# A recommendation tower: one table of 1250 rows moves from gathers to one-hot lookups

## The diff under test

Table 25, with 1250 rows, joins the looked-up tables: it is held as ten chunks of 125 rows where the others have eight. Gathers per tile go from 19 to 18, in five chunks as before (the last has two tables, not three). Lookups per pair of tiles go from 7 to 8, the eighth with 20 matmuls and ten one-hot comparisons. It falls into the last segment of the odd tile, which had no lookup. Sizes and offsets that were the same for all tables are now per table.

```
-SMALL = (10, 13, 17, 19, 21, 23, 24)
+SMALL = (10, 13, 17, 19, 21, 23, 24, 25)
+SMALL_ROWS = (1000,) * 7 + (1250,)
-CH = ROWS // CP
+CH = tuple(r // CP for r in SMALL_ROWS)
+CH_AT = tuple(sum(CH[:k]) for k in range(len(CH)))
+MAX_CH = max(CH)
...
-        onehot = [sb(f"onehot{i}", [CP, CH, BS], F32R) for i in range(2)]
+        onehot = [sb(f"onehot{i}", [CP, MAX_CH, BS], F32R) for i in range(2)]
...
         def raw_table(k):
-            at = (2 + k % RAW // 2) * FT + k % 2 * CH * D
-            return feats[0:CP, at:at + CH * D]
+            at = (2 + k % RAW // 2) * FT + k % 2 * (FT // 2)
+            return feats[0:CP, at:at + CH[k] * D]
...
-            gp.iota(row_no_i[:, :], pattern=[[1, CH]], base=0, channel_multiplier=CH).then_inc(row_no_made, 1)
+            for h in sorted(set(CH)):
+                gp.iota(row_no_i[:, row_nos_at(h):row_nos_at(h) + h], pattern=[[1, h]], base=0, channel_multiplier=h)\
+                    .then_inc(row_no_made, 1)
...
-                for c in range(CH):
-                    made = nc.vector.tensor_scalar(onehot[v % 2][:, c, :], wanted[v % WANTED][0:CP, :],
+                h = CH[v % NS]
+                for c in range(row_nos_at(h), row_nos_at(h) + h):
+                    made = nc.vector.tensor_scalar(onehot[v % 2][:, c - row_nos_at(h), :], wanted[v % WANTED][0:CP, :],
                                                    row_no[:, c:c + 1], None, ALU.is_equal)
...
-                nc.vector.tensor_tensor(table_lo[:, k, :], raw_table(k), table_hi[:, k, :].bitcast(F32),
+                nc.vector.tensor_tensor(part_of(table_lo, k), raw_table(k), part_of(table_hi, k).bitcast(F32),
                                         ALU.subtract).then_inc(lo_ready, 1)
...
-                for c in range(CH):
+                for c in range(CH[k]):
                     for part in (table_hi, table_lo):
-                        last = nc.tensor.matmul(look[:, 0:BS], part[:, k, c * D:(c + 1) * D], onehot[v % 2][:, c, :],
-                                                start=(c == 0 and part is table_hi),
-                                                stop=(c == CH - 1 and part is table_lo))
+                        last = nc.tensor.matmul(look[:, 0:BS], part_of(part, k)[:, c * D:(c + 1) * D],
+                                                onehot[v % 2][:, c, :], start=(c == 0 and part is table_hi),
+                                                stop=(c == CH[k] - 1 and part is table_lo))
```

More of the change, by code:

```diff
@@ L20 @@
 N_TABLES = 26
-SMALL = (10, 13, 17, 19, 21, 23, 24)
+SMALL = (10, 13, 17, 19, 21, 23, 24, 25)
+SMALL_ROWS = (1000,) * 7 + (1250,)
 LARGE = tuple(f for f in range(N_TABLES) if f not in SMALL)
-ROWS = 1000
 CP = 125
-CH = ROWS // CP
+CH = tuple(r // CP for r in SMALL_ROWS)
+CH_AT = tuple(sum(CH[:k]) for k in range(len(CH)))
+MAX_CH = max(CH)
 NS, NG = len(SMALL), len(LARGE)
@@ L88, in tower_program @@
         feats = sb("feats", [P, FEAT_TILES * FT])
-        onehot = [sb(f"onehot{i}", [CP, CH, BS], F32R) for i in range(2)]
-        table_hi = sb("table_hi", [CP, NS, CH * D], F32R)
-        table_lo = sb("table_lo", [CP, NS, CH * D], F32R)
+        onehot = [sb(f"onehot{i}", [CP, MAX_CH, BS], F32R) for i in range(2)]
+        table_hi = sb("table_hi", [CP, sum(CH) * D], F32R)
+        table_lo = sb("table_lo", [CP, sum(CH) * D], F32R)
         wanted = [sb(f"wanted{i}", [P, BS], I32) for i in range(WANTED)]
-        row_no_i = sb("row_no_i", [CP, CH], I32)
-        row_no = sb("row_no", [CP, CH])
+        row_no_i = sb("row_no_i", [CP, sum(sorted(set(CH)))], I32)
+        row_no = sb("row_no", [CP, sum(sorted(set(CH)))])
         one = sb("one", [CP, 1])
@@ L163, in raw_table, with part_of, row_nos_at @@
         def raw_table(k):
-            at = (2 + k % RAW // 2) * FT + k % 2 * CH * D
-            return feats[0:CP, at:at + CH * D]
+            at = (2 + k % RAW // 2) * FT + k % 2 * (FT // 2)
+            return feats[0:CP, at:at + CH[k] * D]
+        def part_of(part, k):
+            return part[:, CH_AT[k] * D:(CH_AT[k] + CH[k]) * D]
+        def row_nos_at(h):
+            return sum(x for x in set(CH) if x < h)
         def tail_bank(n):
@@ L185, in load_table @@
                     sp.wait_ge(pads_ready, k // 2 + 1)
-                src = small_tables[k].rearrange("(p c) d -> p (c d)", c=CH)
+                src = small_tables[k].rearrange("(p c) d -> p (c d)", c=CH[k])
                 for a, b in ((0, 112), (112, CP)):
@@ L255, in round_table @@
                 act.wait_ge(raw_in[k % RAW], 32 * (k // RAW + 1))
-                nc.scalar.activation(table_hi[:, k, :], raw_table(k), ACT.Copy).then_inc(hi_ready, 1)
+                nc.scalar.activation(part_of(table_hi, k), raw_table(k), ACT.Copy).then_inc(hi_ready, 1)
             def empty_lookup(v):
@@ L384, in _ @@
                 nc.vector.memset(slots_of(i)[:, SLOTS:W, :], 0.0).then_inc(pads_ready, 1)
-            dve.wait_ge(row_no_made, 1)
+            dve.wait_ge(row_no_made, len(set(CH)))
             nc.vector.tensor_copy(row_no[:, :], row_no_i[:, :]).then_inc(row_no_ready, 1)
```

## The computation

```
e = jnp.stack([tbl_0[ids[:, 0]], ..., tbl_25[ids[:, 25]]], axis=1)      # 2048 x 26 x 128, float32
combined = concatenate((dense[:, None, :], e), axis=1)                   # 2048 x 27 x 128
interactions = einsum('bfd,bgd->bfg', combined, combined)
z = concatenate((dense, interactions[:, iu, ju]), axis=1)                # iu, ju: upper triangle, k=1
h = concatenate([z, dense], axis=1)
h = maximum(h @ W_top1 + b_top1, 0); h = maximum(h @ W_top2 + b_top2, 0)  # 607 -> 512 -> 256
y = h @ W_top3
```

## The kernel as it stood

| | |
|---|---|
| median of 3 runs | 419.8 us (419.23 to 422.49) |
| profiled execution, its own time | 419.83 us |
| its span | 417.9 us |
| TensorE matmuls (PE) busy | 373.7 us, 89% |
| GpSimd (POOL) busy | 289.9 us, 69% |
| VectorE (DVE) busy | 219.3 us, 52% |
| ScalarE (ACT) busy | 220.8 us, 53% |
| chain that ended last | POOL 69%, issue 22%, PE 6% |
| PE transposes waiting for gathered rows, 70 to 340 us | 8.8 us, 16 times, longest 0.9 |
| PE products waiting for copied features, 70 to 340 us | 3.9 us, 6 times, longest 0.7 |

### Profiler output for the unedited kernel

One profiled execution on the slowest core, in us unless ns is written; L12 is line 12 of the kernel. 1 busy time (PEld: TensorE's weight loads), 2 busy tenths in 40 slices (PEclk: granted clock), 3 DMA queues, 4 the chain that ended last, 5 costly groups with the idle time before them and its releaser, 6 DMA issues.

```text
span 417.9 us, 8030 instructions
## 1 busy us (share of the span) xinstructions
PE 373.7 (89%) x3104; PEld 359.0 (86%) x3104; DVE 219.3 (52%) x603; ACT 220.8 (53%) x452; POOL 289.9 (69%) x311
## 2 busy tenths in 40 slices
PE   0486999999999999989999899989999999979987
PEld 0376999989898998989998899979998999968876
DVE  4499666373736458173746539173754637131341
ACT  2255577365556637463665646464664646463621
POOL 4777777777777777777777777777777777777000
PEclk9999999999999999999999999999999999996998
DMA  7976533222322323222332333223232322122000
GB/s 178 268 188 167 151 84 85 68 76 67 86 75 66 88 69 79 77 71 69 80 87 60 88 76 78 75 69 75 74 89 61 79 58 58 51 53 57 8 0 2
DMA packets 24935, 34.36 MB, mean 82 GB/s; under 512 B 8808, under 2 KB 18552, under 8 KB 24898
## 3 DMA queue, kind: packets, MB, share of 16 engines
q0 software_dynamic: 9728, 19.94, 19.0%
q1 hardware_dynamic: 13090, 13.76, 12.8%
q10 hardware_dynamic: 2080, 0.16, 0.4%
HBM read 33.82 MB, written 0.01 MB: 81 GB/s over the span
## 4 chain that ended last, share of the span: by engine, by line
POOL 69%; issue 22%; PE 6%; DMA 2%; DVE 1%; POOLq 0%; ACT 0%
POOL rows L248 69%; PE prod L456 2%; PE prod L535 1%; DMA ids<-in_gather_ids 1%; PE mlp L485 1%; PE mlp L474 1%; DMA rows<-in_tbl,ids 1%; PE turn L541 0%; DVE table L352 0%; POOLq L80 0%; PE mlp L476 0%; DVE h L366 0%; PE look L466 0%; PE turn L440 0%; DVE pairs L362 0%
## 5 line engine op out<-in xcount | busy, mean ns | idle before, releaser
L248 POOL DMA_INDIRECT rows<-in_tbl,ids x304 | 289.1, 951 | 96.0 <-issue 92.4
L283 ACT ACTIVATE diag<-prod 32x216 f32<-32x216 f32 x256 | 87.4, 342 | 145.7 <-PE prod L456 143.5
L343 DVE TENSOR_SCALAR onehot<-wanted,row_no 125x256 fp32r<-125x256 int32 x448 | 140.2, 383 | 31.1 <-PE look L429 30.9
L429 PE MATMUL look<-onehot,table_hi 125*128 125x256 f32 x448 | 117.1, 298 | 20.9 <-DVE table_lo L391 15.6
L456 PE MATMUL prod<-feats 128*128 128x108 f32 x1024 | 126.1, 277 | 5.8 <-ACT feats L268 5.1
L456 PEld LDWEIGHTS prod<-feats 128*128 128x128 f32 x1024 | 120.8, 194 | 7.7 <-ACT feats L268 6.6
L429 PE MATMUL look<-onehot,table_lo 125*128 125x256 f32 x448 | 112.4, 288 | 0.0
L429 PEld LDWEIGHTS look<-onehot,table_hi 125*128 125x128 f32 x448 | 87.4, 195 | 22.2 <-issue 22.2
L366 DVE TENSOR_SCALAR h<-mlp,b_sb 128x128 f32<-128x128 f32 x90 | 26.0, 345 | 146.8 <-PE mlp L476 99.7
L429 PEld LDWEIGHTS look<-onehot,table_lo 125*128 125x128 f32 x448 | 87.7, 196 | 0.0
L268 ACT ACTIVATE feats<-turn 128x512 f32<-128x512 f32 (+1 forms) x80 | 81.3, 1055 | 3.4 <-PE turn L440 2.1
(11 more groups left out here) (39 smaller groups left out, 91.3 us busy)
## 6 DMA issues: line engine op xcount, KB each, us to landing
wanted<-in_small_ids SPq DMA_DIRECT2D x56, 128.0 KB, 3.2
rows<-in_tbl,ids POOLq DMA_INDIRECT x304, 2.5
feats<-in_tbl SPq DMA_DIRECT2D x7, 448.0 KB
dense<-in_dense_rows SPq DMA_DIRECT2D x16, 64.0 KB, 2.8
w_sb<-in_w_pairs SPq DMA_DIRECT2D x1, 702.0 KB
w_sb<-in_w SPq DMA_DIRECT2D x1, 512.0 KB
feats<-in_tbl SPq DMA_DIRECT2D x7, 52.0 KB
w_sb<-in_w_dense SPq DMA_DIRECT2D x1, 256.0 KB, 9.4
```

The costliest lines, as they stand in the source:

```text
L248: gp.indirect_dma_start(rows[:, q % SLOTS_OF_ROWS, f * D:(f + 1) * D], None, large_tables[g + f], bass.IndirectOffsetOnAxis(ap=ids[:, t, g ...
L283: last = nc.scalar.activation(diag[t % 2][W * i:W * (i + 1), s * SEG_GROUPS * SLOTS:(s + 1) * SEG_GROUPS * SLOTS], prod_part(prod[s % 2], ...
L343: made = nc.vector.tensor_scalar(onehot[v % 2][:, c, :], wanted[v % WANTED][0:CP, :], row_no[:, c:c + 1], None, ALU.is_equal)
L429: last = nc.tensor.matmul(look[:, 0:BS], part[:, k, c * D:(c + 1) * D], onehot[v % 2][:, c, :], start=(c == 0 and part is table_hi), stop= ...
```

## Expected

The prediction took TensorE to take over the bound from GpSimd's gathers. Start about +5 us, seven pairs about -1 us and end -6 us gave -2 us together, so 418.0 us, with a range of 412.5 to 422.5 us.

## Measured

The edit saved 2.0% of the run time.

The kernel after takes 412.3 us (median of 10 runs, 411.3 to 413.67), the kernel before 420.6 us in the same comparison: a ratio of 0.980, with an interval of 0.978 to 0.982. The profiled execution took 412.6 us with a span of 410.8 us, against 417.9 us before. The spans differ by 7.1 us and not by 8.3, as the profiled execution before was 0.8 us faster than its median and the one after 0.3 us slower.

The account below looks back on a forecast made before the run.

Parts of the forecast that it names:

- the whole 20 us: GpSimd's gathers: one fewer in each of 16 tiles, at 1.25 us each, takes 20 us off GpSimd.
- tile 14: The end: tile 14, slowed by gathers to 23.0 us, finds its rows there and needs about 17 us: -6 us.
- the bound moves to TensorE, and most of the 20 us is not collected: Each pair: GpSimd falls to 45.1 us, TensorE gains 2.4 us of lookup, loses 0.2 us of transposes and becomes the bound.
- about -1 us: Seven pairs of tiles: 15 us more matmuls, against 12.7 us of waits that go and some 3.5 us of refilling.
- The sum: The whole kernel in three parts: start about 5 us later, seven pairs about -1 us, end -6 us; together -2 us.
- the 16.2 us of the sum: TensorE's stops in the seven pairs: 12.7 us of waits and some 3.5 us in which the pipeline refills after 22 stops.
- about 5 us later: The start: the eighth table's VectorE steps and a longer lookup make the first products come about 5 us later.
- the hope that the start might hide behind the first tiles' waits: The start: if it hides behind the waits of the first tiles, the kernel gets faster than forecast; no size given.
- The feared new stops: TensorE: removed stops turn into others, half of the 15 us stays, ending at 427 us; slower by over 1%: 0.10.

## Looking back

### Why the prediction was wrong

The forecast was 418.0 us within 412.5 to 422.5 us, most likely unchanged; the kernel took 412.3 us instead of 420.6 us.

**The cause.** The kernel before ran at the pace of GpSimd's gathers, one per 1.25 us. Without the gather of table 25, and without its lookup, the kernel took 398.5 us: the whole 20 us are there to be had. With the lookup added and the gather kept it took 420.2 us, as before. With the gather gone and the lookup in its place, TensorE sets the pace (46.6 us a pair against 45.1 us of gathers), so the lookup takes back 412.3 - 398.5 = 13.8 us and 8.3 us remain (the kernel before took 420.2 us beside these runs and 420.6 us beside the kernel after). By the spans (410.8 us, and 396.6 us without gather and lookup) the lookup pays 5.6 us in the start (48.35 against 42.72 us), 10.9 us in tiles 0 to 13 (320.0 against 309.0), and gets 2.4 us back in tile 14 (16.6 against 19.0), whose rows now lie ready.

**Right: the bound moves to TensorE, and most of the 20 us is not collected.** The chain that ended last is 87% TensorE, and 8.3 of 20 us came through.

**Wrong, and most of the miss: "about -1 us" for tiles 0 to 13.** It was -5.4 us. The mechanism was right, that added matmuls replace stops; the added matmuls were sized well (15 us), the stops were not. The sum took 12.7 us of waits from a window of 70 to 340 us for a stretch that reaches from 42 to 367 us, where the view has 14.2 us in 25 stops, and 3.5 us for the pipeline to refill.

For the stops for rows, about half of the gathers from tile 3 on were left out of the kernel before, with all transposes kept, so that rows were always ready. Tiles 0 to 13 then took 311.6 us (43.48 to 355.12) in place of 325.4 us. The stops were worth 13.8 us, where the view of waits shows 9.1 us. (One, of 0.6 us in tile 1, went because TensorE began 1.5 us later in this run; the others went with the gathers.) One of them, in the kernel before, and the same segment with rows ready:

```profile
86.77 1.93 PE L456 MATMUL prod<-feats 128*128 128x108 f32 x16
89.23 0.66 PE L440 MATMUL turn<-ident,rows 128*128 128x128 f32 x4 [0.53 <-DMA rows<-in_tbl,ids]
...
91.97 1.93 PE L456 MATMUL prod<-feats 128*128 128x108 f32 x16
```

```profile
87.64 0.59 PE L457 MATMUL prod<-feats 128*128 128x108 f32 x4
...
92.09 1.93 PE L457 MATMUL prod<-feats 128*128 128x108 f32 x16
```

The segment takes 5.20 us with the stop and 4.45 us without: the stop cost 0.75 us and is shown as 0.53. The 17 segments with such a stop are 12.8 us longer in all, 0.2 us more for each than the view shows. Four others, in which the view of TensorE's matmuls has no stop, are 1.0 us longer; there the weight loads wait 0.2 to 0.4 us for rows. Together that is the 13.8 us. The Trainium skill ("TensorE: Matmul & The Clock Gate", "⑤ NX overlap") tells why a stop can cost more than is shown: the end of one matmul overlaps the next one's columns, and only a matmul that stands alone shows it. The trace agrees in that every stop cost more than its idle time; as it models the ends of matmuls, how much of the 0.2 us is this overlap is not shown.

The other stops were those for copied features. From the kernel with rows always ready to the kernel after, tiles 0 to 13 grow by 8.3 us, not by 15, because the eighth lookup falls where TensorE stood for features. This is the last segment of tile 3, first with rows ready and no eighth lookup, then in the kernel after:

```profile
122.97 1.26 PE L457 MATMUL prod<-feats 128*128 128x108 f32 x10
...
128.13 2.04 PE L457 MATMUL prod<-feats 128*128 128x108 f32 x16 [0.67 <-ACT feats L269]
```

```profile
128.71 1.93 PE L469 MATMUL prod<-feats 128*128 128x108 f32 x16
...
135.32 0.93 PE L469 MATMUL prod<-feats 128*128 128x108 f32 x7
```

It grows from 5.16 to 6.61 us, by 1.45 us, though the 20 matmuls of the lookup take 2.5 us there; the stop is gone. So these stops were worth 15 - 8.3 = 6.7 us, and both kinds together 20.5 us, not the 16.2 us of the sum.

**Too small: "about 5 us later" for the start.** It was 6.35 us. VectorE's part came about as forecast: the low part of the last table ends at 43.5 us instead of 39.0 us, 4.5 us later. The lookup behind it, to the first products, takes 4.7 us (43.64 to 48.35) where the last one before took 2.9 us (39.10 to 42.00). Four more matmuls at 0.12 us are 0.5 us of that difference. The other 1.3 us, which the forecast had not, is the clock: most of this lookup runs at a granted clock of 0.50 after TensorE's 2.3 us wait, with 0.21 to 0.22 us from matmul to matmul. The longer start is fully on the path: without the eighth lookup of the first two tiles the kernel took 407.4 us instead of 412.3 us. So the hope that the start might hide behind the first tiles' waits was no reason for the faster result.

**Right: tile 14.** It took 16.6 us instead of 23.0 us, -6.4 us where -6 was forecast. Part of that is the clock: between 376 and 382 us the kernel before ran at a granted clock of 0.50, right behind its 2.2 us stop for rows, and one segment of products took 3.33 us in place of 1.93.

**Not in the sum: 1.6 us at the end.** The last first layer took 2.94 us after and 4.57 us before. With rows always ready it took 4.57 us too, and with 18 gathers and no eighth lookup 2.94 us, all behind the same short waits. So this is likely a difference between executions and not the change's doing; that is argued from one profile of each kernel and not shown. If so, up to 1.6 us of the 8.3 us are not the change's, and this is more than the 0.2 us by which the time lies below the range.

**The feared new stops did not come.** For 427 us, half of the 15 us of added matmuls had to stay on top of the old time, as new stops took the place of the old ones. From 70 to 340 us TensorE's view of waits is empty after the change.

### What to carry to other kernels

When two engines need nearly the same time, compare their work per round without stops, not their busy shares: the slower one after the change sets the new time, here 46.6 us of matmuls against 45.1 us of gathers. Add up the waits over exactly the stretch that the sum is about, and take them as a lower bound: here 9.1 us shown for rows cost 13.8 us. Work that is added where the engine stands anyway costs less than its length: 2.5 us of matmuls lengthened their segment by 1.45 us. Work that lengthens the start counts in full once the engine behind it never waits again, and it can also meet a lower clock there.

### What the runs showed of the hardware that was not expected

A wait of 2.2 to 2.4 us of TensorE was followed by a granted clock of 0.50 in each of four places: ahead of the slow segment of tile 14 in the kernel before, ahead of the eighth lookup in the start of the kernel after, and twice in the run that added the lookup and kept the gather. There it was the start again, and tile 14, where 16 matmuls of the second layer took 3.06 us behind a stop of 2.41 us, against 1.95 us elsewhere. The first of these places, in the kernel before:

```profile
374.56 0.66 PE L440 MATMUL turn<-ident,rows 128*128 128x128 f32 x4 [2.21 <-DMA rows<-in_tbl,ids]
```

```profile
376.00:378.00 2.00, 2.00 (x11) 2.00 (x11) 0.00 (x0) 0.88 (x3) 1.67 (x2) 0.50 0.26 66
```

The last layers, which have several waits of 0.6 to 1.0 us in a row, took their usual time in four of the six profiled executions; in the other two 24 matmuls took 4.57 us in place of 2.94, with the granted clock at 0.50 for part of them, and the waits ahead of them were the same to 0.03 us.

The column of the granted clock does not show every such stretch. In all six executions TensorE waits 4.7 to 5.8 us ahead of the second lookup, at about 20 us, and the matmuls behind start 0.21 to 0.22 us apart, as at 0.50. The column shows 0.50 there in two of them and 1.00 in the other four. So early in an execution the steps from matmul to matmul tell more than the column.
